# Scoring two attention tiles side by side, one in each half of TensorE's rows

## The edit

xᵀ now stands whole in both halves of the rows, and q only once: its first 512 columns in the upper, its last 512 in the lower half. The two tiles of a step are tile j and tile j + 4 of the unit; `score` takes both at once, tile j in the upper rows and tile j + 4 in the lower, and waits for both score buffers first. `query` makes q in four quarters of 256 columns, two per bank. The matrix G and its copies shrink to 64 columns, the transposes of x for a batch double, and for output layers the copied operand is the moving one. The loops of VectorE, ScalarE and GpSimd keep their order.

```diff
     def tile_of(t):
         p = t // 2
-        return p // STEPS_IN, 2 * (p % STEPS_IN) + (1 - t % 2)
+        return p // STEPS_IN, p % STEPS_IN + TPH * (t % 2)
...
-        x_t = sb("x_t", [P, 2, HALF])
+        x_t = sb("x_t", [P, 2, N])
         sums = sb("sums", [P, 4, HALF])
-        q = sb("q", [P, 2, N])
+        q = sb("q", [P, 2, HALF])
...
             def query(u):
...
-                for half in range(2):
-                    rows = slice(half * C, (half + 1) * C)
-                    bank, full = bank_for("query", u, half)
-                    if kind(u) == HEAD:
-                        pe.matmul(bank, gram[rows, units[u][2], :], xs[rows, :], start=True, stop=True).then_inc(full, 1)
...
+                    places = [bank_for("query", u, side) for side in range(2)]
+                    for half in range(2):
+                        for side in range(2):
+                            rows, (bank, full) = slice(side * C, (side + 1) * C), places[side]
+                            last = pe.matmul(bank[half * C:(half + 1) * C, 0:QUARTER], gram[rows, units[u][2], :],
+                                             x_t[rows, batch(u) % 2, at(0, 2 * half + side, QUARTER)],
+                                             start=True, stop=True)
+                            if half:
+                                last.then_inc(full, 1)
...
-            def score(t):
-                u, i = tile_of(t)
-                slot, n = t % 2, t // 2
-                xs = x_t[:, batch(u) % 2, :] if kind(u) == HEAD else sums[:, batch(u) % 4, :]
+            def score(p):
+                u, j = p // STEPS_IN, p % STEPS_IN
+                own = q[:, u % 2, at(0, j, P)] if kind(u) == HEAD else sums[:, batch(u) % 4, at(0, j, P)]
                 for half in range(2):
                     wait_taken(pe, "query", u, half)
-                wait_count(pe, taken[slot], n)
-                for half in range(2):
-                    rows = slice(half * C, (half + 1) * C)
-                    last = pe.matmul(S[:, slot, at(0, half, HALF)], q[rows, u % 2, at(0, i, P)], xs[rows, :],
-                                     start=True, stop=True)
-                last.then_inc(scored[slot], 1)
+                for side in range(2):
+                    wait_count(pe, taken[side], p)
+                for half in range(2):
+                    for side in range(2):
+                        rows = slice(side * C, (side + 1) * C)
+                        last = pe.matmul(S[:, side, at(0, half, HALF)], own[rows, :], x_t[rows, batch(u) % 2, at(0, half, HALF)],
+                                         start=True, stop=True)
+                        if half:
+                            last.then_inc(scored[side], 1)
...
                 if p + 1 < TOTAL:
-                    score(late(p + 1))
-                    score(early(p + 1))
+                    score(p + 1)
...
             def take_query(u):
                 for half in range(2):
                     bank, free = wait_filled(act, "query", u, half)
-                    act.activation(q[:, u % 2, at(0, half, HALF)], bank, ACT.Copy).then_inc(free, 1)
+                    if kind(u) == HEAD:
+                        act.activation(q[:, u % 2, at(0, half, QUARTER)], bank[:, 0:QUARTER], ACT.Copy).then_inc(free, 1)
+                    else:
+                        act.activation(x_t[:, batch(u) % 2, at(0, half, HALF)], bank, ACT.Copy).then_inc(free, 1)
```

More of the change, by code:

```diff
@@ L33 @@
 HALF = N // 2
+QUARTER = N // 4
 PAIRS = B // 2
@@ L168, in mix_part @@
         return (u, j) if kind(u) else (None, None)
-    take_banks(("x_t", 0), 1)
+    take_banks(("x_t", 0), 2)
     take_banks(("query", 0), 2)
@@ L179, in attention_stream @@
         if name:
-            take_banks((name, u), 1 if name in ("x_t", "values") else 2)
+            take_banks((name, u), 1 if name == "values" else 2)
     with ExitStack() as local:
@@ L193, in attention_stream @@
         head_w, out_w = sb("head_w", [P, HEADS, HID]), sb("out_w", [P, HEADS, C])
-        gram, head_b = sb("gram", [P, HEADS, P]), sb("head_b", [P, HEADS])
+        gram, head_b = sb("gram", [P, HEADS, C]), sb("head_b", [P, HEADS])
         bias = sb("bias", [P, C])
-        x_t = sb("x_t", [P, 2, HALF])
+        x_t = sb("x_t", [P, 2, N])
         sums = sb("sums", [P, 4, HALF])
-        q = sb("q", [P, 2, N])
+        q = sb("q", [P, 2, HALF])
         tiles = sb("tiles", [P, RING, N])
@@ L208, in attention_stream @@
         y = sb("y", [P, NT, C])
-        paired = sb("paired", [P, TPH, 2, C])
+        paired = sb("paired", [P, NT, 2, C])
         scratch = nc.dram_tensor("st_scratch", [2, N], F32, kind="Internal").ap()
@@ L272, in query @@
             def query(u):
-                xs = x_t[:, batch(u) % 2, :] if kind(u) == HEAD else sums[:, batch(u) % 4, :]
                 if kind(u) == HEAD:
-                    wait_taken(pe, "x_t", units.index((HEAD, batch(u), 0)), 0)
+                    for half in range(2):
+                        wait_taken(pe, "x_t", units.index((HEAD, batch(u), 0)), half)
                     pe.wait_ge(grams_in, 2)
+                    places = [bank_for("query", u, side) for side in range(2)]
[7 more added lines that the diff above has]
+                                last.then_inc(full, 1)
@@ L277, in query @@
                 else:
                     wait_taken(pe, "out", units.index((HEAD, batch(u), HEADS - 1)), 0)
-                for half in range(2):
-                    rows = slice(half * C, (half + 1) * C)
-                    bank, full = bank_for("query", u, half)
-                    if kind(u) == HEAD:
-                        pe.matmul(bank, gram[rows, units[u][2], :], xs[rows, :], start=True, stop=True).then_inc(full, 1)
-                    else:
-                        pe.matmul(bank, k[f"dup{half}"][:, :], xs, start=True, stop=True).then_inc(full, 1)
+                    for half in range(2):
+                        bank, full = bank_for("query", u, half)
+                        pe.matmul(bank, k[f"dup{half}"][:, :], sums[:, batch(u) % 4, :], start=True, stop=True).then_inc(full, 1)
@@ L287, in turn_x @@
             def turn_x(u):
                 pe.wait_ge(paired_in, batch(u) + 1)
[L289 to L292, removed]
+                for half in range(2):
+                    bank, full = bank_for("x_t", u, half)
+                    for t in range(TPH):
+                        last = pe.transpose(bank[:, at(0, t, P)], paired[:, half * TPH + t].rearrange("p a c -> p (a c)"),
+                                            k["ident"][:, :])
+                    last.then_inc(full, 1)
@@ L369, in _ @@
                     pe.wait_ge(w_taken, h // 4 + 1)
-                last = pe.matmul(S[:, h // 4, HALF + (h % 4) * P:HALF + (h % 4 + 1) * P], wt[:, h, :], wt[:, h, :],
+                last = pe.matmul(S[:, h // 4, HALF + (h % 4) * C:HALF + (h % 4 + 1) * C], wt[:, h, :], wt[:, h, 0:C],
                                  start=True, stop=True)
@@ L374, in _ @@
             query(0)
-            score(late(0))
-            score(early(0))
+            score(0)
             for p in range(END):
@@ L467, in _ @@
                 dve.tensor_copy(gram[:, 4 * g:4 * g + 4, :],
-                                S[:, g, HALF:N].rearrange("p (h d) -> p h d", h=4)).then_inc(grams_in, 1)
+                                S[:, g, HALF:HALF + 4 * C].rearrange("p (h d) -> p h d", h=4)).then_inc(grams_in, 1)
             for p in range(END):
@@ L509, in take_query @@
                     bank, free = wait_filled(act, "query", u, half)
-                    act.activation(q[:, u % 2, at(0, half, HALF)], bank, ACT.Copy).then_inc(free, 1)
+                    if kind(u) == HEAD:
+                        act.activation(q[:, u % 2, at(0, half, QUARTER)], bank[:, 0:QUARTER], ACT.Copy).then_inc(free, 1)
+                    else:
+                        act.activation(x_t[:, batch(u) % 2, at(0, half, HALF)], bank, ACT.Copy).then_inc(free, 1)
             def take_x(u):
-                bank, free = wait_filled(act, "x_t", u, 0)
-                act.activation(x_t[:, batch(u) % 2, :], bank, ACT.Copy).then_inc(free, 1)
+                for half in range(2):
+                    bank, free = wait_filled(act, "x_t", u, half)
+                    act.activation(x_t[:, batch(u) % 2, at(0, half, HALF)], bank, ACT.Copy).then_inc(free, 1)
             def take_values(u):
@@ L578, in pair @@
                 if b:
-                    wait_filled(pool, "x_t", units.index((HEAD, b - 1, 0)), 0)
-                pool.tensor_copy(paired.rearrange("p t a c -> p a t c"),
-                                 x_cur[:, :, b, :].rearrange("p (a t) c -> p a t c", a=2)).then_inc(paired_in, 1)
+                    wait_filled(pool, "x_t", units.index((HEAD, b - 1, 0)), 1)
+                pool.tensor_copy(paired[:, :, :, :], x_cur[:, :, b, :].unsqueeze(2).broadcast_to([P, NT, 2, C])).then_inc(paired_in, 1)
             pair(0)
@@ L607, in late_layers @@
```

(1 more changed line is left out.)

## What the kernel has to compute

```python
def gat_layer(x, graph, W, b):
    h = x @ W
    s = jnp.einsum('bnd,bmd->bnm', h, h) * graph
    s = jnp.where(s == 0.0, NEG_INF, s)
    a = jax.nn.softmax(s, axis=2)
    return jnp.einsum('bnm,bmd->bnd', a, h) + b
heads = jax.vmap(lambda W, b: gat_layer(flow_x, graph, W, b))(Wh, bh)
...
x = jax.nn.leaky_relu(cat, negative_slope=0.01)
out = gat_layer(x, graph, W_out, b_out)
```

## Where the time went without the edit

| | |
|---|---|
| median of 3 runs | 2675.53 us (2672.97 to 2676.08) |
| profiled execution | 2671.66 us, span 2669.9 us |
| TensorE busy | 2573.9 us (96%) |
| VectorE busy | 2092.7 us (78%) |
| ScalarE busy | 1705.4 us (64%) |
| GpSimd busy | 1411.2 us (53%) |
| granted TensorE clock, mean | 0.985 |

### Its profile

One profiled execution on the slowest core, in us unless ns is written; L12 is line 12 of the kernel. 1 busy time (PEld: TensorE's weight loads), 2 busy tenths in 40 slices (PEclk: granted clock), 3 DMA queues, 4 the chain that ended last, 5 costly groups with the idle time before them and its releaser, 6 DMA issues. The chain is left out here.

```text
span 2669.9 us, 37603 instructions
## 1 busy us (share of the span) xinstructions
PE 2573.9 (96%) x13467; PEld 1321.5 (49%) x13467; DVE 2092.7 (78%) x3200; ACT 1705.4 (64%) x3101; POOL 1411.2 (53%) x382
## 2 busy tenths in 40 slices
PE   7999999999999999999999999999899999999886
PEld 4454555555445455555545454545434445444554
DVE  7988888889889888898888989887373546457447
ACT  5777777777777777777777777776201134344556
POOL 6777777677677677767777777766410100000100
PEclk9999999999999999999999999999899999999888
DMA  4000000000000000000000000000100000000000
GB/s 111 9 13 13 9 9 9 13 9 9 13 9 9 13 9 9 9 13 13 9 13 13 9 13 9 13 9 1 28 1 1 1 1 5 3 2 5 5 5 13
DMA packets 106635, 30.48 MB, mean 11 GB/s; under 512 B 96150, under 2 KB 97238, under 8 KB 106454
## 3 DMA queue, kind: packets, MB, share of 16 engines
q1 hardware_dynamic: 106454, 28.08, 5.1%
HBM read 25.70 MB, written 2.36 MB: 11 GB/s over the span
## 5 line engine op out<-in xcount | busy, mean ns | idle before, releaser
L591 POOL TENSOR_SCALAR st_floor_l<-st_tiles 128x1024 bf16<-128x1024 f32 x288 | 1305.4, 4533 | 524.1 <-DVE st_tiles L409 524.1
L504 ACT ACTIVATE st_weights_t<-st_turn 128x512 f32<-128x512 f32 x1152 | 624.2, 598 | 424.9 <-PE st_turn L318 424.8
L409 DVE TENSOR_TENSOR st_tiles<-st_S,graph 128x1024 f32<-128x1024 f32 x576 | 703.4, 1221 | 165.2 <-PE st_S L309 163.1
L497 ACT ACTIVATE st_tiles<-st_tiles,st_neg_max 128x1024 f32<-128x1024 f32 x576 | 666.4, 1157 | 10.7 <-DVE st_neg_max L422 10.4
L318 PEld LDWEIGHTS st_turn<-ident,st_tiles 128*128 128x128 f32 x4608 | 492.7, 141 | 258.3 <-issue 129.6
L318 PE MATMUL st_turn<-ident,st_tiles 128*128 128x128 f32 x4608 | 579.4, 278 | 5.7 <-ACT st_tiles L497 4.6
L309 PE MATMUL st_S<-st_x_t,st_q 64*128 64x512 f32 x2048 | 510.1, 615 | 2.0 <-ACT st_q L510 1.2
L332 PE MATMUL st_mix<-st_weights_t,x_cur 128*64 128x512 f32 x2048 | 495.9, 605 | 0.0
L422 DVE CUSTOM_DVE_ANT_0 st_tiles<-st_tiles,st_floor_e 128x1024 f32<-128x1024 f32 x288 | 352.5, 1224 | 7.7
L422 DVE CUSTOM_DVE_ANT_0 st_tiles<-st_tiles,st_floor_l 128x1024 f32<-128x1024 f32 x288 | 351.2, 1219 | 0.0
L332 PEld LDWEIGHTS st_mix<-st_weights_t,x_cur 128*64 128x64 f32 x2048 | 124.2, 136 | 329.8 <-issue 326.5
(11 more groups left out here) (165 smaller groups left out, 2186.3 us busy)
## 6 DMA issues: line engine op xcount, KB each, us to landing
st_scale<-st_scratch SPq DMA_DIRECT2D x128, 128.0 KB, 3.5
graph<-in_adj SPq DMA_DIRECT2D x8, 512.0 KB, 9.0
x_cur<-in_x SPq DMA_DIRECT2D x8, 256.0 KB, 4.9
out<-x_cur SPq DMA_DIRECT2D x8, 256.0 KB, 2.6
la_w<-in_L_gnn_weight SPq DMA_DIRECT2D x6, 256.0 KB, 4.5
st_scratch<-st_row_inv SPq DMA_DIRECT2D x64, 4.0 KB
st_head_w<-in_L_gnn_Wh SPq DMA_DIRECT2D x2, 256.0 KB, 4.0
st_out_w<-in_L_gnn_W_out SPq DMA_DIRECT2D x1, 256.0 KB, 11.3
```

The costliest lines, as they stand in the source:

```text
L409: dve.tensor_tensor(tiles[:, t % RING, :], S[:, slot, :], k["graph"][:, i, :], ALU.mult).then_inc(taken[slot], 1)
L497: act.activation(tiles[:, t % RING, :], tiles[:, t % RING, :], ACT.Exp, bias=neg_max[:, u % 4, i:i + 1], scale=-1.0, accum_out=row_sum[:, ...
L504: act.activation(weights_t[:, u % 2, g * TPH:(g + 1) * TPH, at(0, i, P)], bank.rearrange("p (t n) -> p t n", t=TPH), ACT.Copy).then_inc(fr ...
L591: pool.tensor_scalar(floor_l[:, p % 2, :], tiles[:, late(p) % RING, :], 0.0, NEG_HEADS, ALU.is_equal, ALU.mult).then_inc(floor_l_in, 1)
```

## Expected

It took TensorE, running without a gap in the first layer's attention (two thirds of the span), as the bound. A new stall losing 13 to 33 us, with nothing net for the query, gave 2694 us, range 2667 to 2716.

## On the chip

Run time went up by 1.9%.

The changed kernel took 2723.77 us (median of 4 runs, 2721.82 to 2728.1) against 2675.81 us before: a ratio of 1.0191, 95% interval 1.0178 to 1.0204, or 48.0 us more. It is slower, as forecast, by more than twice the forecast loss, and outside the range.

A forecast was written before the change was run, and what follows sets the result against it.

The forecast's parts named there:

- forecast loss: Whole kernel: 13 to 33 us lost over some 130 attention steps without side work, nothing net from the query; 2694 us predicted.
- the side: Whole kernel: slower, given a chance of 0.68, against 0.19 for faster by over 0.2% and 0.13 for within 0.2%.
- The scores keep their time: First layer's attention, TensorE: the eight passes of a pair of scores stay at 1.99 us.
- VectorE starts later by the other tile's share: Attention step: VectorE's first product starts about 2.15 us after the score begins, instead of 1.18 us.
- A small stall in the steps without side work: Attention steps without side work: next score 0.1 to 0.25 us later, some 130 steps, 13 to 33 us lost.
- The steps with query or back work are long enough to hide it: Attention steps with query or back work: long enough to hide the later product, so no loss there.
- The query gives nothing net: Query on TensorE: eight passes of half the columns instead of four; nothing net allowed.
- four passes side by side: Query on TensorE: perhaps 0.3 us less; with no stall, 64 queries give back 0.25 us each, 2660 us.

## Review

### Why the prediction was right on the side and wrong on the size

The main cause of the 48 us: TensorE makes the scores of a step's two tiles, an early and a late one, in eight passes, and with the two tiles' passes taken in turn the late tile, which VectorE multiplies first, is done only with the last of the eight. VectorE starts its work 2.06 us after the score instead of 1.18, and at the end of each unit (a head of a batch) its sum of the heads frees a PSUM bank so late that TensorE's transposes of finished tiles wait 0.43 us for it and score follows score after 8.03 instead of 7.45 us. Over the 69 unit ends after the first two units that is +38.7 us. With the sum moved ahead of the instruction before it in VectorE's order (the early tile's floor), and nothing else altered in the changed kernel, the kernel took 2686.46 us: 37.3 us back. The same move in the kernel before left the time where it was (2672.01 against 2675.56 us, ratio 0.9982 to 1.0001).

**The scores keep their time: right.** The forecast said that already before two multiplications ran side by side, one in each half of the rows, so that the two tiles' 1.99 us would stay. It stayed: in both kernels the eight passes start two by two, at most 0.04 us apart, and one such pair follows the other after 0.39 to 0.53 us. The Trainium skill, TensorEngine Tiling (Array Packing), section Tiling Modes, lists two tiles of 64 rows by 128 columns and says that different tiles can load and multiply in parallel; the trace agrees.

**VectorE starts later by the other tile's share: right.** The forecast put VectorE's first product 2.15 us after the score began; measured 2.06.

**A small stall in the steps without side work: right.** The forecast was that the next score waits 0.1 to 0.25 us for VectorE's second product in some 130 steps, 13 to 33 us; measured 0.10 and 0.07 us in the usual step and 14.5 us over 125 steps. Two small misses cancel in it: in one such step that product ended 5.56 us after the score and not 5.65, and the score's weights were loaded 0.22 us after its end and not 0.08.

**"The steps with query or back work are long enough to hide it": the step that failed.** This put the loss in the long steps at nothing; the step at the unit's end lost 0.58 us nearly every time, 38.7 us in all. The forecast looked only at the next thing that TensorE asks of VectorE, the free score buffer, and there the long steps do have time. It overlooked a second release further down VectorE's order: the sum of the heads empties the bank that `out`, the last multiplication for a head, filled, and the second tile's transposes need that bank in the same step. Before, VectorE stood waiting for `out` there (0.21 us) and its sum ended while the first tile was being turned. With VectorE's work 0.9 us later that wait is gone, and the sum, which comes after the floor, ends too late. The longest step of a usual unit was thus the one with the largest loss.

**The query gives nothing net: wrong, in the other direction.** Eight passes of 256 columns took 0.66 us against 1.03 us for four of 512, and the step with the query fell from 6.58 to 6.36 us (medians), over 70 such steps 13.8 us. The forecast had named four passes side by side as possible and gave them no weight in the sum; they do start in fours, 0.01 us apart. Not all of it reaches the step, as the query now starts 1.92 us after the score and not 1.82. The Trainium skill, TensorEngine Tiling (Array Packing), section Tiling Modes, lists four tiles of 64 by 64 and says that tiles operate independently; the trace agrees.

**What the joint wait is worth** (TensorE starts a pair only when both score buffers are free)**:** nothing by itself. With it alone, tile still after tile, the kernel before took 2674.69 us (ratio 0.9993 to 1.0012). With the passes in turn as well, still in the old layout and with the old query, it took 2732.38 us. That is 8.6 us more than the changed kernel, which has the cheaper query (13.8 us) and the doubled transposes of x (3.1 us).

**The sum:** 14.5 us in the steps without side work, 3.1 where x is transposed twice, -13.8 with the query, +38.7 at the unit's end and +7.3 in the first two units make up, but for rounding, the 49.7 us between the first and the last score; the forecast's net 18.5 us was the first term alone. It had no term for the doubled transposes of x and none for the first two units.

In those two units TensorE waited 10.1 us in six stretches for VectorE's products, where its waits of the kernel before came to 6.2 us. The first three scores also took 3.78, 2.99 and 2.94 us instead of 1.99, 3.7 us more, with passes of up to 1.22 us instead of 0.59 to 0.69. From 24.7 to 35.0 us, just after waits of 2.65 and 2.06 us, the mean granted clock was 0.71, so part of that stretch ran at the lower of its two levels (1.2 GHz); from 16.5 to 60 us of the kernel before it was 1.00. For the first slow score, 18.3 to 22.1 us, the profile has 1.00, so the cause of that one stays open. About 4 us more of the profiled span, 1.7 ahead of the first score and 2.5 behind the last, were not explained.

**The side was right in part by luck.** In the full units the forecast's own loss of 14.5 us is nearly all given back by the query's 13.8 us, for which the forecast allowed nothing. What made the kernel 48 us slower is mainly the unit's end, where it saw no loss; with that loss taken away the kernel was 10.9 us slower than before (ratio 1.0027 to 1.006), about the size of what the first two units and the doubled transposes of x cost.

### What to carry to other kernels

When a change lets an engine start later, follow its queue to the end of the step and list every buffer that it releases, not only the one that the changed instructions ask for; a ring of banks that several kinds of work share ties a release far down one engine's order to the busiest engine. Running two tiles side by side instead of one after the other ends both at the later time, so the consumer of the first loses the overlap although the pair is no slower (here 2.06 us instead of 1.18 to the first product). A release that the busiest engine needs belongs ahead of work that nobody waits for yet: here that order of two instructions was worth 37.3 us in the changed kernel and nothing in the kernel before.

### What the runs showed of the hardware that was not expected

Quarters of 64 by 64 ran four at a time: eight passes of 256 columns stream the same 2048 columns in all as four passes of 512, which started in pairs 0.42 us apart, but started in fours 0.25 us apart and took 0.66 us busy instead of 1.03. The step won only 0.22 us, as the new query started 0.10 us later after the score. A wait of 0.43 us on a bank cost 0.58 us from score to score (8.03 against 7.45): the transposes that run on as 16 in 2.01 us take 1.09 and 1.07 us as two groups of eight, so a stall in their midst also costs the overlap of the two groups, 0.15 us.
